# Fused tokenizer, attention and experts on one core: key features' high halves as a view, table stores moved mid-tile, tokenizer head reordered

## The edit

In the tokenizer, the features' and weights' slots get another order, so that each DMA writes contiguous slots in the tile from contiguous rows in memory (before, every second slot); a weight pair has 8 loads in place of 10, and its sine and cosine halves have semaphores and splits of their own. The first batch's six steps go in the order FIRST, in which the second step uses the first weight pair again, on the other half batch. One sine of a single column is placed ahead of the first rounding. The second batch is written out, and the loops begin at the third.

In keys and values, the cast is gone: kf has four buffers of float32, and its high half is the upper 16 bits of each, read in place by VectorE, GpSimd and TensorE. The store of the first table half comes between the two halves of the first tile of the next batch, on ScalarE and on VectorE.

```diff
...
         quarter = sb("quarter", [P, 1], F32)
+        warm = sb("warm", [P, 1], F32)
         xt = sb("xt", [P, 2, NS, HALF], F32)
         near = sb("near", [P, NS, HALF], I32)
         feat = sb("feat", [P, RING, 2 * NS, HALF], F32)
...
-        w_in = [sem(f"w_in{i}") for i in range(PAIRS)]
+        w_in = [[sem(f"w_in{i}{part}") for part in "sc"] for i in range(PAIRS)]
         bands_in, txt_in, later_in = sem("bands_in"), sem("txt_in"), sem("later_in")
...
+        FIRST = ((0, 0), (1, 0), (0, 1), (0, 2), (1, 1), (1, 2))
+        LATER = tuple((u, i) for u in range(2) for i in range(PAIRS))
+
+        def at(b, p):
+
+            return (FIRST if isinstance(b, int) and b == 0 else LATER)[p]
+
+        def ahead(b, p, n):
+            return (b, p + n) if p + n < STEPS else (b + 1, p + n - STEPS)
+
+        def behind(b, p):
+            return (b, p - 1) if p else (b - 1, STEPS - 1)
+
+        def new_pair(b, p):
+            return isinstance(b, int) and b == 0 and p in (0, 2, 3)
+
+        def ends(b, u):
+
+            early = isinstance(b, int) and b == 0 and u == 0
+            return STEPS * b + (4 if early else PAIRS * (u + 1))
...
-                        sp.dma_start(xt[lanes, u, 0:NS:2, :], x[b, u, 0:TAIL, 0:FULL + 1]).then_inc(x_in[u], 16)
-                        sp.dma_start(xt[lanes, u, 1:NS:2, :], x[b, u, TAIL:P, 0:FULL]).then_inc(x_in[u], 16)
+                        sp.dma_start(xt[lanes, u, 0:FULL + 1, :], x[b, u, 0:TAIL, 0:FULL + 1]).then_inc(x_in[u], 16)
+                        sp.dma_start(xt[lanes, u, FULL + 1:NS, :], x[b, u, TAIL:P, 0:FULL]).then_inc(x_in[u], 16)
...
-                        sp.dma_start(w_f[i][lanes, 0:NS:2], tok_w[0:TAIL, n, 0:FULL + 1]).then_inc(w_in[i], 16)
-                        sp.dma_start(w_f[i][lanes, 1:NS:2], tok_w[TAIL:P, n, 0:FULL]).then_inc(w_in[i], 16)
-                        sp.dma_start(w_f[i][lanes, NS:2 * NS - 1:2], tok_w[0:TAIL, n, FULL + 1:SLOTS]).then_inc(w_in[i], 16)
-                        sp.dma_start(w_f[i][lanes, NS + 1:2 * NS:2], tok_w[TAIL:P, n, FULL + 1:SLOTS]).then_inc(w_in[i], 16)
-                        sp.dma_start(w_f[i][lanes, 2 * NS - 1:2 * NS], tok_w[TAIL:P, n, FULL:FULL + 1]).then_inc(w_in[i], 16)
+                        sp.dma_start(w_f[i][lanes, 0:FULL + 1], tok_w[0:TAIL, n, 0:FULL + 1]).then_inc(w_in[i][0], 16)
+                        sp.dma_start(w_f[i][lanes, FULL + 1:NS], tok_w[TAIL:P, n, 0:FULL]).then_inc(w_in[i][0], 16)
...
+                        sp.dma_start(w_f[i][lanes, NS:NS + FULL], tok_w[0:TAIL, n, FULL + 1:SLOTS]).then_inc(w_in[i][1], 16)
+                        sp.dma_start(w_f[i][lanes, NS + FULL:2 * NS], tok_w[TAIL:P, n, FULL:SLOTS]).then_inc(w_in[i][1], 16)
...
                 load(0, 0)
                 load_w(0)
+                load(0, 1)
                 load_w(1)
-                load(0, 1)
                 load_w(2)
+                for u in range(2):
+                    sp.wait_ge(reduced, ends(0, u))
+                    load(1, u)
...
-                sp.wait_ge(w_lo_ready, PAIRS)
+                sp.wait_ge(w_lo_ready, 2 * PAIRS)
...
+                def multiply_high(b, p):
+                    u, i = at(b, p)
+                    s = STEPS * b + p
+                    first = isinstance(b, int) and b == 0
...
                     for part in range(2):
+                        if first:
+                            pe.wait_ge(w_lo_ready, 2 * i + part + 1)
                         pe.wait_ge(wave_ready, 2 * s + part + 1)
...
+                def high_weights(b, p, part):
+                    if new_pair(b, p):
+                        i = at(b, p)[1]
+                        slots = slice(part * NS, (part + 1) * NS)
+                        act.wait_ge(w_in[i][part], 64)
+                        nc.scalar.activation(w_b[:, i, slots, 0:DIM], w_f[i][:, slots], ACT.Copy).then_inc(w_hi_ready, 1)
+
+                def waves(b, p):
+                    r = p % RING
+                    high_weights(b, p, 0)
+                    act.wait_ge(cos_ready, STEPS * b + p + 1)
                     nc.scalar.activation(feat[:, r, 0:NS], feat[:, r, 0:NS], ACT.Sin, scale=TWO_PI).then_inc(wave_ready, 1)
+                    high_weights(b, p, 1)
                     nc.scalar.activation(feat[:, r, NS:2 * NS], feat[:, r, NS:2 * NS], ACT.Sin, bias=quarter[:, 0:1],
                                          scale=TWO_PI).then_inc(wave_ready, 1)
...
+                def batch(b):
+                    for p in range(STEPS):
+                        waves(b, p)
+                        if isinstance(b, int) and b == 0 and p == 0:
+                            round_turns(0, 1)
+                        round_turns(*ahead(b, p, 2))
+                        if isinstance(b, int) and b == 0:
+                            if p == STEPS - 1:
+                                store_h(0, 0)
+                        elif p % PAIRS == 1:
+                            store_h(b + p // PAIRS - 1, 1 - p // PAIRS)
 
...
+                nc.scalar.activation(warm[:, :], quarter[:, :], ACT.Sin)
...
+                round_turns(0, 0)
+                batch(0)
+                batch(1)
+                with act.Fori(2, BATCH - 1) as b:
+                    batch(b)
+                batch(BATCH - 1)
...
+                def batch(b):
+                    for p in range(STEPS):
+                        if new_pair(b, p):
+                            i = at(b, p)[1]
+                            for part in range(2):
+                                slots = slice(part * NS, (part + 1) * NS)
+                                dve.wait_ge(w_hi_ready, 2 * i + part + 1)
+                                nc.vector.tensor_tensor(w_b[:, i, slots, DIM:2 * DIM], w_f[i][:, slots],
+                                                        w_b[:, i, slots, 0:DIM], ALU.subtract).then_inc(w_lo_ready, 1)
+                        reduce(*ahead(b, p, 1))
+                        lows(b, p)
+                        if isinstance(b, int) and b == 0:
+                            if p == STEPS - 1:
+                                add_h(0, 0)
+                        elif p % PAIRS == 1:
+                            add_h(b + p // PAIRS - 1, 1 - p // PAIRS)
...
@@ -452,8 +488,8 @@
...
-        kf = sb("kf", [P, 2, HH, 2, DH], F32)
-        kf_hi = sb("kf_hi", [P, 4, HH, 2, DH], BF16)
+        kf = sb("kf", [P, 4, HH, 2, DH], F32)
+        kf_hi = kf[:, :, :, :, :].bitcast(BF16)[:, :, :, :, 1::2]
...
-                    for s in (kf_hi_ready, kpos_lo_ready, kneg_lo_ready, v_hi_ready, v_lo_ready):
+                    for s in (kpos_lo_ready, kneg_lo_ready, v_hi_ready, v_lo_ready):
                         pe.wait_ge(s, 2 * (TPB * b + t) + hf + 1)
                     if t == 0 and not first_batch:
                         pe.wait_ge(kv_lo_ready, 2 * b - 1 + hf)
@@ -564,15 +600,11 @@
...
                     act.wait_ge(projected, 2 * n + hf + 1)
-                    if not (early and t == 0):
-                        act.wait_ge(kf_hi_ready, 2 * n + hf - 1)
-                        act.wait_ge(kpos_lo_ready, 2 * n + hf - 1)
-                        act.wait_ge(kneg_lo_ready, 2 * n + hf - 1)
-                    src = ps_p[:, hf, 0, 0:HC].rearrange("p (h d) -> p h d", h=HH)
-                    nc.scalar.activation(kf[:, hf, :, 0, :], src, ACT.Relu)
-                    nc.scalar.activation(kf[:, hf, :, 1, :], src, ACT.Relu, scale=-1.0).then_inc(kf_ready, 1)
                     if not (early and 2 * t + hf < 3):
                         act.wait_ge(summed, 2 * n + hf - 2)
+                    src = ps_p[:, hf, 0, 0:HC].rearrange("p (h d) -> p h d", h=HH)
+                    nc.scalar.activation(kf[:, m, :, 0, :], src, ACT.Relu)
+                    nc.scalar.activation(kf[:, m, :, 1, :], src, ACT.Relu, scale=-1.0).then_inc(kf_ready, 1)
                     nc.scalar.activation(v_hi[:, m, :, 0:DH], ps_p[:, hf, 1, 0:HC].rearrange("p (h d) -> p h d", h=HH),
                                          ACT.Copy).then_inc(v_hi_ready, 1)
...
                         key_features(n, t, 0, first)
-                        if t == 1 and not first:
-                            store_kv(b - 1, 1)
+                        if t < 2 and not first:
+                            store_kv(b - 1, t)
...
-                        if t == 0 and not first:
-                            store_kv(b - 1, 0)
...
-                    nc.vector.tensor_copy(kf_hi[:, m], kf[:, hf]).then_inc(kf_hi_ready, 1)
-                    dve.wait_ge(kf_hi_ready, 2 * n + hf + 1)
-                    nc.vector.tensor_tensor(kf_lo[:, m, :, 1, :], kf[:, hf, :, 1, :], kf_hi[:, m, :, 1, :],
+                    nc.vector.tensor_tensor(kf_lo[:, m, :, 1, :], kf[:, m, :, 1, :], kf_hi[:, m, :, 1, :],
                                             ALU.subtract).then_inc(kneg_lo_ready, 1)
                     dve.wait_ge(v_hi_ready, 2 * n + hf + 1)
...
                         halves(n, t, 0, first)
```

(97 more changed lines are left out.)

## The program it belongs to

```python
# tokenizer: x (8, 3, 512, 192), six frequency bands, W (192, 6912)
xb = 2.0 * pi * xyz[..., None] * freq_bands
feat = concatenate([sin(xb), cos(xb)], axis=-1).reshape(b, n, -1)
h = einsum('bnf,of->bno', feat, W)            # 8 x 512 tokens of 192
h = concatenate([h, txt], axis=1)             # 8 x 640 tokens
...
# keys and values of the attention, on the layer-normalized h
k, v = x @ Wk, x @ Wv                         # 12 heads of 64
kf = concatenate([relu(k), relu(-k)], axis=-1)
kv = einsum('bhnd,bhnm->bhdm', kf, v)         # one 128 x 64 table for each head and batch
ksum = kf.sum(axis=2)
```

## Baseline

| | |
|---|---|
| time, median of 3 runs | 2598.04 us (2595.62 to 2599.95) |
| profiled execution, its own time | 2596.41 us |
| its span | 2594.6 us |
| TensorE busy over the span | 2397.1 us (92%) |
| VectorE busy | 2081.3 us (80%) |
| ScalarE busy | 1849.9 us (71%) |
| GpSimd busy | 1294.7 us (50%) |
| the cast of the key features' high half, one, 530 to 850 us | 628 ns, x75 |
| a weight load of the tables' products from that cast's output, 530 to 850 us | 98 ns |
| ScalarE's first relu of a tile, and of the tile after it | at 627.30 and 632.17 us |
| granted TensorE clock, 515 to 620 us | 0.96 |
| granted TensorE clock, 620 to 760 us | 0.94 |

### Its profile

How to read it: one execution, slowest core, us unless ns; L and a number is a source line. 1 busy time by engine, 2 the same in 40 slices (tenths; PEclk the granted TensorE clock), 3 DMA queues, 4 the chain that set the end, 5 groups by cost and what they waited for, 6 DMA issues and landing times. The chain is left out here.

```text
span 2594.6 us, 61547 instructions
## 1 busy us (share of the span) xinstructions
PE 2397.1 (92%) x21902; PEld 1695.1 (65%) x22138; DVE 2081.3 (80%) x3269; ACT 1849.9 (71%) x2910; POOL 1294.7 (50%) x1259
## 2 busy tenths in 40 slices
PE   3999999788879999999999999999999999999946
PEld 2777777555546666666666666666666666666634
DVE  6999999788877878787878787878778787878652
ACT  6676677455558777777777777777787877777741
POOL 0000000265556666666666666666666666666530
PEclk8999999899989999999999999999999999999965
DMA  7421120111100000000000000000000000000001
GB/s 141 119 53 39 36 55 18 46 44 36 36 19 2 1 0 0 0 0 0 0 0 0 0 0 0 0 0 0 0 0 0 0 0 0 0 0 0 1 7 61
DMA packets 39689, 46.28 MB, mean 18 GB/s; under 512 B 4096, under 2 KB 35840, under 8 KB 39320
## 3 DMA queue, kind: packets, MB, share of 16 engines
q1 hardware_dynamic: 38488, 45.11, 7.3%
q10 hardware_dynamic: 1152, 0.51, 0.1%
HBM read 41.67 MB, written 3.93 MB: 18 GB/s over the span
## 5 line engine op out<-in xcount | busy, mean ns | idle before, releaser
L996 ACT ACTIVATE phi<-ps_t,betat,gt 64x512 f32<-64x512 f32 (+1 forms) x1280 | 850.9, 665 | 17.1
L1200 POOL TENSOR_TENSOR phi_lo<-phi 128x512 bf16<-128x512 f32 x480 | 506.9, 1056 | 557.2 <-ACT phi L996 557.2
L923 PE MATMUL ps_y<-staging,o_hi 128*128 128x384 bf16 x1920 | 468.7, 326 | 20.1 <-DVE o_lo L1113 20.1
L923 PE MATMUL ps_y<-staging,o_lo 128*128 128x384 bf16 x1920 | 469.0, 326 | 0.0
L923 PE MATMUL ps_y<-wf_lo,o_hi 128*128 128x384 bf16 x1920 | 468.9, 326 | 0.0
L1192 POOL TENSOR_TENSOR q_ssq<-q_ssq,half 128x8 f32<-128x8 f32 x240 | 439.0, 1829 | 18.8
L1113 DVE TENSOR_TENSOR o_lo<-ps_u,o_hi 128x512 bf16<-128x512 f32 x240 | 164.5, 685 | 213.8 <-ACT o_hi L1006 213.8
L154 PE MATMUL acc<-w_b,feat 128*128 128x384 bf16 x1728 | 295.8, 331 | 42.7 <-DVE w_b L266 39.4
L1006 ACT ACTIVATE o_hi<-ps_u 128x512 bf16<-128x512 f32 x240 | 143.4, 598 | 241.2 <-PE ps_u L909 241.1
L154 PEld LDWEIGHTS acc<-w_b,feat 128*128 128x128 bf16 x1728 | 168.7, 99 | 158.2 <-DVE w_b L266 40.0
L923 PEld LDWEIGHTS ps_y<-staging,o_lo 128*128 128x128 bf16 x1920 | 187.8, 98 | 124.2
(11 more groups left out here) (214 smaller groups left out, 5457.0 us busy)
## 6 DMA issues: line engine op xcount, KB each, us to landing
xt<-in_x_dram SPq DMA_DIRECT2D x32, 320.0 KB, 5.6
wf_f<-in_wf_dram SPq DMA_DIRECT2D x24, 384.0 KB, 3.2
xt<-in_x_dram SPq DMA_DIRECT2D x32, 256.0 KB, 6.0
out_dram<-h SPq DMA_DIRECT2D x8, 480.0 KB, 4.6
staging<-in_wq_t_dram SPq DMA_DIRECT2D x1, 3072.0 KB, 10.7
staging<-in_tok_w_dram SPq DMA_DIRECT2D x12, 192.0 KB, 8.7
staging<-in_kv_w_dram SPq DMA_DIRECT2D x1, 1536.0 KB, 14.7
h<-in_tok_w_dram SPq DMA_DIRECT2D x6, 192.0 KB, 10.4
```

Of the source, the lines that this page charges most:

```text
L923: last = nc.tensor.matmul(ps_y[:, n, 0:HC], lhs, w[part][:, c, n * HC:(n + 1) * HC], start=c == 0 and lhs is oh and part == 'wf_hi', stop= ...
L996: last = nc.scalar.activation(phi[sign * DH:(sign + 1) * DH, j % 2, a:b, head, :], ps_t[rows, a * P:b * P].rearrange("p (i n) -> p i n", n ...
L1200: nc.gpsimd.tensor_tensor(phi_lo[:, j % 2, :, head], phi[:, j % 2, :, head], phi_hi[:, j % 2, :, head], ALU.subtract).then_inc(s["phi_lo_d ...
```

## Timing with the edit

The kernel now needs 1.8% less time.

The changed kernel takes 2550.74 us (median of 4 runs, 2549.66 to 2551.8) against 2597.54 us before; the ratio is 0.9819, with a 95% interval of 0.9802 to 0.9836. That is 46.8 us less. The profiled execution took 2549.66 us, its span is 2547.8 us.

A forecast was written before the change was run, and what follows sets the result against it. VectorE was taken to bound the tokenizer's steady step, and TensorE with waits the keys-and-values stage. The head's 9 us and keys and values' 18 + 10 + 6 = 34 us made 43 us off 2598: 2555 us, between 2540 and 2574.

The forecast's parts named there:

- 34 us for keys and values: Keys-and-values stage, a TensorE stage with waits: 18 us and 10 us of waits removed plus 6 us of clock.
- 9 us for the head: Tokenizer's head: halved splits and pair 0 used for two steps start the chain earlier, 9 us that carry through.
- the wait for the table's low half: Keys and values, seven batch boundaries: TensorE waits 19.1 us for the first table's low half; nearly all, 18 us, goes.
- the wait for the low half of v: Keys and values: TensorE waits 15.8 us on a VectorE in arrears; perhaps 10 us of it goes.
- Keys and values, the clock: After a boundary the clock averages 0.75 over 6 us, 1.5 us lost each, 10 in seven; 6 us counted on.
- Keys and values, VectorE as the reason: VectorE reaches the low halves late; dropping two 0.63 us casts from each tile's 4.9 us and storing earlier removes waits.
- exposed weight loads at a stride of 4 bytes: Keys and values, rival: each load costs 0.10 us, not 0.03; 67 us, net 2622; held unlikely, slower overall 0.02.
- the fourth subtraction: Tokenizer's head: VectorE's fourth subtraction of low halves, which began at 71.3 us, begins at about 62 us.
- the halved splits: Tokenizer's head: halving the weight-pair splits that release TensorE; one of two reasons for the 9 us.
- the first weight pair used for two steps: Tokenizer's head: pair 0 serves two steps before pair 1 is needed; the other reason for the 9 us.

## Review

### Why the prediction was right, and where its terms were off

The main cause, outright: in the keys-and-values stage VectorE had no slack in the first tiles of each batch, and TensorE waited for it and then, behind most of the boundaries, ran at a lower clock. Late in a batch both kept pace (TensorE busy for 4.87 of 5 us, 629 to 634 us before), but from 646 to 656 us, behind a batch boundary, VectorE was busy for 9.74 of 10 us and TensorE for 8.06 only; behind the seven boundaries, VectorE's share of such a stretch was 9.06 to 9.75 of 10 us. Removing VectorE's cast of the key features' high half gave 22.0 us by itself (2590.2 to 2568.2 us with the store left late), and moving the store of the first table half forward gave 17.5 us more (2568.2 to 2550.7 us). In the other order the store gave 15.2 us (2590.2 to 2575.1 us) and the cast's removal 24.4 us. The tokenizer's head gave the other 8.0 us (2598.2 to 2590.2 us with the new tokenizer and the old keys-and-values stage). Together 47.5 us, against 46.8 us measured for the whole change, whose own comparison had the kernel before at 2597.5 us; the prediction had said 43 us, 2555 us, and 2550.7 us was measured. By stage it had said 34 us for keys and values, where 39.5 us came, and 9 us for the head, where 8.0 us came. The two stretches, before (length, then busy time of TensorE, its weight loads, VectorE, ScalarE and GpSimd, then the granted clock, DMA share and GB/s):

```profile
629.00:634.00 5.00, 4.87 (x61) 3.49 (x60) 4.50 (x11) 2.79 (x7) 2.54 (x3) 1.00 0.00 0
...
646.00:656.00 10.00, 8.06 (x105) 5.66 (x102) 9.74 (x19) 6.30 (x15) 8.53 (x8) 1.00 0.13 37
```

- **Keys and values, the waits.** The forecast took 18 us off the wait for the table's low half and 10 us off the wait for the low half of v, 28 us. TensorE's idle time in the stage fell by 27.7 us (39.1 to 11.4 us), but the two terms were mis-sized in opposite ways. The wait for the low half of v went from 15.8 to 0.2 us, 15.6 us in place of 10. This is VectorE's arrears: with the cast removed and the store left late it was already down to 0.6 us, with the cast kept and the store early it was still 11.6 us. The wait for the table went from 19.1 to 7.0 us, 12.1 us in place of 18. What remains, six times about 1.2 us, is the wait for the second table half. Its store comes behind the first half of the next tile, as before. Before, no such wait showed; TensorE had just been held up at the first table half, which would hide it. That reason is read from the order of the program and was not tried.
- **Keys and values, the clock.** The forecast took one boundary, a mean clock of 0.75 over 6 us, multiplied it by seven to 10 us, and then counted 6 of them, without a row that gives the discount. 11.3 us came (TensorE busy for 196.9 us before and 185.6 us after with the same products). This is the largest miss of the sum. Nor was it one boundary times seven: in the profiled execution of the kernel before, the clock fell behind six of the seven, to a mean of 0.72 to 0.75 over 6 us, a mix of 1.2 and 2.4 GHz, which is 1.5 to 1.7 us each and 9.8 us in all; behind the other, with TensorE idle for the same 2.69 us, it stayed at 1.00. In the changed kernel TensorE is idle for 1.18 us at most at a boundary, and the clock is 1.00 behind all seven. With the cast removed but the store late, the idle time was 2.2 us and the clock still fell behind six of seven: 0.95 over the stage and 194.3 us busy. So most of the clock's part came back with the place of the store, and not with the cast.
- **Keys and values, VectorE as the reason.** This was right, and it is the part that had a rival: the cast was also a link between ScalarE's features and GpSimd's subtraction, and the features had two buffers in place of four. With an idle cast of the same size put into the changed kernel, chain and buffers stayed short and deep, and the time went back up by 36.3 us, to 2587.0 us. That alone overstates the cast, since GpSimd's subtraction now ran beside it: VectorE's cast and subtraction took 124.2 us in the stage, against 101.2 us with the real cast. With GpSimd made to start behind the idle cast, the kernel's ratio to the one before was 0.9905 (0.989 to 0.992), that of the kernel with the real cast, two buffers and the early store (0.9917, 0.99 to 0.9933). So the four buffers and a TensorE that does not wait for the cast gain nothing that can be measured while VectorE still has the cast to do.
- **The view itself.** The prediction held exposed weight loads at a stride of 4 bytes to be unlikely, as the attention's products already followed each other by 0.03 us. In the changed kernel the tables' products from the view start at 590.09, 590.12 and 590.15 us, the same 0.03 us, and before, from the packed tile, they started at 544.90, 544.93 and 544.97 us. The Trainium skill, "TensorE: Matmul & The Clock Gate", section "Weight-path perf modes — Fast Weight Load (FWL) and DoubleRow", gives the read pattern of the fast load as "4 chunks of 32 columns, packed or strided"; the trace agrees in so far as a packed and a strided tile give the same 0.03 us here.
- **The head of the tokenizer.** The size was right (9 us forecast, 8.0 us measured; the fourth subtraction at 62 forecast, 63.5 us measured). Of its two reasons, the halved splits and the first weight pair used for two steps, the second fell: it gives nothing that can be measured. With the steps back in the order of before, the kernel's ratio was 0.9816 (0.9802 to 0.9829) against 0.9819. What the traces put in its place is VectorE's order, together with an earlier start; neither was tried by itself. Before, a pair's low halves were made behind a reduction that waited for the products of the step before, and the next products waited for those low halves: the serial chain cost VectorE waits for TensorE's products of 2.87, 4.21 and 2.68 us, 9.8 us in the head. In the changed kernel the low halves come first, and these waits are gone, also with the steps in the order of before. VectorE's first work also starts at 12.45 in place of 14.08 us, since ScalarE's table is loaded at 0.75 us, while it has nothing to do, and not behind the arrival of x at 10.46 us; a second load of 1.28 us, at 22.05 us before, is gone too. Part of this is given back to two waits of 1.85 and 3.36 us for ScalarE. In all VectorE is idle for 25.6 us ahead of its fourth subtraction of low halves in the kernel before, and for 17.6 us in the changed one, which is the 8.0 us. How much the halved splits and the larger DMA packets add within the 8 us stays open. The chain before, in VectorE's timeline:

```profile
35.43 2.62 DVE L236 SCALAR_TENSOR_TENSOR feat<-xt,fr,near 128x2304 f32<-128x2304 f32 x1 [2.87 <-PE acc L154]
...
39.36 3.75 DVE L266 TENSOR_TENSOR w_b<-staging,w_b 128x3456 bf16<-128x3456 f32 x1
...
52.18 2.62 DVE L236 SCALAR_TENSOR_TENSOR feat<-xt,fr,near 128x2304 f32<-128x2304 f32 x1 [4.21 <-PE acc L154]
...
67.41 2.62 DVE L236 SCALAR_TENSOR_TENSOR feat<-xt,fr,near 128x2304 f32<-128x2304 f32 x1 [2.68 <-PE acc L154]
```

### What to carry to other kernels

Where VectorE is nearly as full as TensorE in a stretch, read its arrears there and not its busy share over the stage: the waits of TensorE for one VectorE result add up across different lines, and each operation taken off pays at all of them. A high half that can be read as the upper 16 bits of the float32 needs no operation at all, on any engine. Short stalls of TensorE at a regular place can also cost clock afterwards, here most of 11.3 us beside 27.7 us of waiting. With the cast gone, the early store cut the stall at a boundary from 2.2 to 1.2 us, and TensorE was idle for 7.3 us less but also busy for 8.7 us less. And where a producer is reordered, ask first which wait stands ahead of it in its own queue.

### What the runs showed of the hardware

VectorE and GpSimd, side by side on operands in SBUF, took longer here, and it turned a shorter chain into a slower kernel. VectorE's subtraction of the key features with both inputs in SBUF had a median of 559 ns in the changed kernel and a longest of 1144 ns; the one of v, with one input in PSUM, kept 0.55 to 0.57 us throughout. GpSimd's own subtraction of the key features took 834 to 1224 ns when it started behind the idle cast, and up to 1842 ns when it started beside it. Starting GpSimd beside an idle cast made the cast and this subtraction take 1.55 us together, and starting it behind the cast 1.33 us; over 80 halves that is 18.1 us of VectorE, and the kernel's ratio went from 0.9958 to 0.9905. The Trainium skill, "SBUF — State Buffer", section "Who interferes with whom", says that a VectorE instruction with two SBUF inputs contends with a GpSimd instruction that reads SBUF, and one with a single SBUF input outside the two-port modes does not; these durations agree.

TensorE's clock did not fall behind every stall, and the length of the stall alone does not say when. At the seven batch boundaries of the keys-and-values stage, in one profiled execution of each kernel (a fall is a mean granted clock of 0.72 to 0.78 over the next 6 us; behind the others it was 1.00):

| kernel | TensorE idle at a boundary | the clock fell behind |
|---|---|---|
| before | 2.68 to 2.95 us | 6 of 7 |
| cast removed, store late | 2.17 to 2.18 us | 6 of 7 |
| idle cast | 2.27 to 2.28 us | 4 of 7 |
| cast kept, store early | 1.77 to 2.29 us | 2 of 7, both of 1.8 us |
| idle cast, GpSimd behind it | 2.10 to 2.25 us | 1 of 7, the one of 2.10 us |
| changed | 1.14 to 1.18 us | none |

The stretch behind the stall of 2.69 us that cost no clock, in the kernel before, to be held against the 0.75 behind the next stall of the same length:

```profile
611.00:617.00 6.00, 6.00 (x82) 4.33 (x79) 4.62 (x11) 3.51 (x8) 2.61 (x3) 1.00 0.22 66
```

What decides between two stalls of the same length, these runs do not show.
